# A gated cross-attention layer on eight cores: weight blocks loaded whole instead of in two halves

## The chip, the cores and the metric

One Trainium2 chip, all eight of its cores. Each core runs the same program on one of the eight batch elements, with its own copy of every weight in memory; nothing is exchanged between cores. The metric is the time on the device of the slowest core, in microseconds (us).

## The reference

Per batch element there are 128 tokens of width 512 (`x`), 128 context tokens of width 512 (`ctx`), a mask, and a position bias for each of 32 heads of width 128. All of it is float32.

```python
h_q = rmsnorm(layernorm(x)) * ln_weight @ w_q.T     # 32 heads x 128
h_k, h_v = ctx @ w_k.T, ctx @ w_v.T
score = softmax(where(m, h_q . h_k + position_bias, -inf))   # masked again after
x = x + tanh(g_xattn) * (layernorm(x) + (score . h_v) @ w_out.T)
n = layernorm(x)
x = x + tanh(g_ffn) * (n @ W_base.T + b_base + 2 * sum over the top 2 of 8 experts: weight_e * (n @ A_e.T) @ B_e.T)
```

The four attention weights have 4096 x 512 elements each and `W_base` 512 x 512: 33 MB of weights that are read once.

## The kernel before

**Blocks.** The heads are taken in eight groups of four. A group needs four blocks of weights, key, query, value and output, and each block is 128 partitions by 8 KB, that is 1 MB. `BLOCKS` lists the 33 blocks in the order in which they are loaded: key, query, value of group 0; then for each later group its key, query and value and the output block of the group before; at the end the output block of group 7 and the base weights. In memory a block lies contiguous, 128 rows of 8 KB, and a row holds four chunks of 2 KB, one for each 128 of the 512 contracted columns.

**Loading.** SyncE's queue (SP) issues every load in that order (`load`, from line 203). The blocks go round a ring of eight buffers, `raw`. Before a load into a used buffer SP waits until the block eight places earlier has been consumed. `LOADS` gives the transfers for a block: one for each of the first three, two for each of the other 30, so that these come as two halves of 512 KB, each 128 rows of 4 KB at a pitch of 8 KB. Each half has a semaphore of its own in `raw_in`. The bias of a group (256 KB) is issued behind its value block.

**Consuming.** `wait_loaded` (line 184) waits for the half that holds a piece; `PIECES` says into how many pieces the computation cuts a block (four for the first three blocks, two for the rest). Key blocks, and the query blocks of groups 0 to 2 and 7, are multiplied by TensorE in full float32 straight from `raw` (`stationary`, line 550; 32 matmuls for a block). Value, output and base blocks, and the query blocks of groups 3 to 6 (`TURNED`), are first split into two float32r parts, a piece at a time: ScalarE copies the upper part (`upper`, line 304, its activation on line 310), VectorE subtracts it from the raw value for the lower part (`lower_piece`, line 409, on line 411), and TensorE multiplies in three passes (`three_passes`, line 564). Split queries are copied to `q_sb` by ScalarE, transposed by TensorE and copied to `qt_sb` by VectorE.

**Order.** Every engine's order is written out by hand. In groups 3 to 6 ScalarE does, in this order (from line 356): upper part of the value block's first half; the copy of the keys (`kt_sb`); the copy of the transposed probabilities of the group before (`pt_sb`); the value block's second half; the copy of the queries (`q_sb`); the attention's upper part; the output block's two halves; the copy of the values; the four exponentials; the next query block's halves. TensorE does (from line 660): keys, transposes of the probabilities, queries, attention of the group before, transposes of the queries, values of the first half, scores, values of the second half, output of the group before. After group 7 comes a tail: the second layer norm, the router, the base product and the experts.

Of the kernel before, what the change touches and what calls it, by code (L numbers as in the profile page):

```python
# [16 lines left out]
DC = D // P  # L17
# [3 lines left out]
W = GH * P  # L21
# [11 lines left out]
BLOCKS = [(kind, 0) for kind in (KEY, QUERY, VALUE)]  # L33
# [7 lines left out]

QUARTERED = 3
PIECES = [4] * QUARTERED + [2] * (len(BLOCKS) - QUARTERED)

LOADS = [1] * QUARTERED + [2] * (len(BLOCKS) - QUARTERED)
RAW_RING = 8


# [15 lines left out]
def split_count(n, piece):  # L64

    return sum((k, i) <= (n, piece) and (k, i) not in UNSPLIT for k in SPLIT for i in range(PIECES[k]))


def flamingo_block(nc, x, ctx_t, mask, small, bias, w_k, w_q, w_v, w_o, w_base, w_lora, w_up, b_base, out):
    weights = {KEY: w_k, QUERY: w_q, VALUE: w_v, OUTPUT: w_o}  # L70
    stack = ExitStack()
    with stack:
        def sb(name, shape, dt=F32):
            return stack.enter_context(nc.sbuf_tensor(name, shape, dt))

        def sem(name):
            return stack.enter_context(nc.semaphore(name))
# [24 lines left out]
        raw = sb("raw", [P, RAW_RING, DC, W])  # L102
# [35 lines left out]
        ps_lora, ps_hwt, ps_y = ps_at, ps_pt, (ps_v, ps_s)  # L138

        ctx_in, x_in, small_in, mask_in = sem("ctx_in"), sem("x_in"), sem("small_in"), sem("mask_in")  # L140
        raw_in = [[sem(f"raw_in{n}_{i}") for i in range(2)] for n in range(RAW_RING)]
        bias_in = [sem(f"bias_in{n}") for n in range(2)]
        lora_in, up_in, bb_in = sem("lora_in"), sem("up_in"), sem("bb_in")

# [29 lines left out]
        def cols(k):  # L174
            return slice(P * k, P * k + P)

        def chunks(n, piece, pieces=PIECES):
            size = DC // pieces[n]
            return slice(size * piece, size * piece + size)

        def span(part):
            return slice(P * part[0], P * part[1])

        def wait_loaded(engine, n, piece):

            at = piece * LOADS[n] // PIECES[n]
            uses = [k for k in range(n % RAW_RING, n + 1, RAW_RING) if LOADS[k] > at]
            engine.wait_ge(raw_in[n % RAW_RING][at], 16 * len(uses))

        def raw_of(n, piece):  # L190
            return raw[:, n % RAW_RING, chunks(n, piece), :]
# [4 lines left out]
        def part_of(n, piece, part):  # L196
            return split[:, slot(n), part, chunks(n, piece), :]
# [2 lines left out]

        @block.sync
        def _(sp):
            def load(n, piece):
                kind, g = BLOCKS[n]
                own = chunks(n, piece, LOADS)
                before = n - RAW_RING
                if before >= 0 and piece == 0:
                    if before == AT[VALUE, 0]:

                        sp.wait_ge(block_used, before + 1)  # L210
                    elif before in SPLIT:

                        sp.wait_ge(lower_ok, split_count(before, PIECES[before] - 1))
                    else:

                        sp.wait_ge(block_used, before + 1)
                whole = w_base if kind == BASE else weights[kind][g]
                src = whole[:, W * own.start:W * own.stop].rearrange("p (c n) -> p c n", n=W)
                sp.dma_start(raw[:, n % RAW_RING, own, :], src).then_inc(raw_in[n % RAW_RING][piece], 16)  # L219

            def load_bias(g):
                if g >= 2:

                    sp.wait_ge(bm_ok, g - 1)
                sp.dma_start(bias_sb[:, g % 2, :, :], bias[g, :, :, :]).then_inc(bias_in[g % 2], 16)  # L225

            sp.dma_start(x_sb[:, :], x).then_inc(x_in, 16)
            sp.dma_start(ctx_raw[:, :, :], ctx_t).then_inc(ctx_in, 16)
            load(0, 0)
            sp.dma_start(small_sb[:, :], small).then_inc(small_in, 16)  # L230
            sp.dma_start(mask8[:, :], mask).then_inc(mask_in, 16)
            for n in range(1, len(BLOCKS)):
                for piece in range(LOADS[n]):
                    load(n, piece)
                kind, g = BLOCKS[n]
                if kind == VALUE:
                    load_bias(g)
                    if g == BB_WITH:
                        sp.dma_start(bb[:, :], b_base).then_inc(bb_in, 16)  # L239
            sp.dma_start(lora_w[:, :, :].rearrange("p c n -> p (c n)"), w_lora).then_inc(lora_in, 16)  # L240
            sp.dma_start(up_w[:, :], w_up).then_inc(up_in, 16)

            sp.wait_ge(y_ok, 1)
            sp.dma_start(out[:, HALVES[0]], y_sb[:, HALVES[0]]).then_inc(stored, 16)
            sp.wait_ge(stored, 16 * len(HALVES))
# [56 lines left out]
        @block.scalar  # L302
        def _(act):
            def upper(n, piece):
                wait_loaded(act, n, piece)
                at = SPLIT.index(n)
                if at >= SPLIT_RING and piece == 0:

                    act.wait_ge(block_used, SPLIT[at - SPLIT_RING] + 1)
                act.activation(part_of(n, piece, 0), raw_of(n, piece), ACT.Copy).then_inc(upper_ok, 1)  # L310

            def upper_block(n):
                for piece in range(PIECES[n]):
                    if (n, piece) not in UNSPLIT:
                        upper(n, piece)
# [229 lines left out]
        def _(pe):  # L545
# [4 lines left out]
            def stationary(kind, g):  # L550

                n = AT[kind, g]
                dst, tokens = (ps_q, xt) if kind == QUERY else (ps_k, ctx_raw)
                for c in range(DC):
                    if c % (DC // PIECES[n]) == 0:
                        wait_loaded(pe, n, c * PIECES[n] // DC)
                    if (kind, g) == (QUERY, 0):
                        pe.wait_ge(xt_ok[c // 2], c % 2 + 1)
                    for h in range(GH):
                        mm = pe.matmul(dst[:, cols(h)], raw[:, n % RAW_RING, c, cols(h)], tokens[:, c, :],  # L560
                                       start=c == 0 and h == 0, stop=c == DC - 1 and h == GH - 1, skip_group_check=True)
                mm.then_inc(block_used, 1)

            def three_passes(dst, left, right, first, last):
                for n, (a, b) in enumerate(((0, 0), (0, 1), (1, 0))):
                    mm = pe.matmul(dst, left[a], right[b], start=first and n == 0, stop=last and n == 2, skip_group_check=True)  # L566
                return mm

            def wait_split(n, c):
                if c % (DC // PIECES[n]) == 0:  # L570
                    pe.wait_ge(lower_ok, split_count(n, c * PIECES[n] // DC))

            def right(n, c):
                return split[:, slot(n), 0, c, :], split[:, slot(n), 1, c, :]

            def values(g, own):
                n = AT[VALUE, g]
                for c in own:
                    if (n, c * PIECES[n] // DC) in UNSPLIT:
                        wait_loaded(pe, n, c)  # L580
                        pe.matmul(ps_v[:, :], ctx_raw[:, c, :], raw[:, n % RAW_RING, c, :], start=c == 0, stop=False,
                                  skip_group_check=True)
                        continue
                    wait_split(n, c)
                    mm = three_passes(ps_v[:, :], (ctx_hl[:, 0, c, :], ctx_hl[:, 1, c, :]), right(n, c), c == 0, c == DC - 1)
                if c == DC - 1:
                    mm.then_inc(block_used, 1)
# [63 lines left out]
            for n in range(2):  # L651
                transposes(ps_xt[n], xs, xt_ps, PAIRS[n])
            pe.wait_ge(ctx_in, 16)
            stationary(KEY, 0)
            stationary(QUERY, 0)
            values(0, (0, 1))
            score_products(0)
            pe.wait_ge(ctx_lo_ok, 1)
            values(0, (2, 3))
            for g in range(1, G):  # L660
                stationary(KEY, g)
# [93 lines left out]
def build_program(shapes):  # L755

    nc = bass.Bass("TRN2", target_bir_lowering=False)
    args = {name: nc.dram_tensor(f"in_{name}", shape, dt, kind="ExternalInput").ap() for name, (shape, dt) in shapes.items()}
    args["out"] = nc.dram_tensor("out_y", (P, D), F32, kind="ExternalOutput").ap()
    flamingo_block(nc, **args)  # L760
    return nc
# [15 lines left out]
```

## Time and profile before

| what | value |
|---|---|
| time, median of 3 runs | 151.57 us (151.41 to 152.99) |
| time of the profiled execution | 150.59 us |
| span of its slowest core (core 6) | 149.1 us |
| spans of the other cores | 145.4 to 147.7 us |
| TensorE busy, core 6 | 136.5 us, 92% of the span |
| VectorE, ScalarE busy, core 6 | 89.6 us, 82.9 us |
| moved by DMA, core 6 | 38.48 MB, mean 258 GB/s |

The profile is of one execution on core 6, the slowest. A span runs from a core's first instruction to its last; the time of the execution is 1.5 us longer than the longest span. In rows of the trace, a name such as `raw<-in_w_v` reads "the tile `raw`, written from the value weights in memory", L310 is a line of the kernel, and times are microseconds from the start of the core's span.

### The profile page before, as it was taken

The page shows a single profiled execution, that of the slowest core. Times are in us where ns is not written, and L with a number is a line of the kernel's source. Part 1 is how long each engine was busy: PE and PEld are TensorE (multiplying, and loading weights), DVE is VectorE, ACT ScalarE, POOL GpSimd, SP SyncE. Part 2 cuts the span into 40 slices and gives each one's busy share as a digit, 9 for nine tenths or more (in the row PEclk, how much of TensorE's full clock was granted, in tenths as well). Part 3 has the DMA queues.
Part 4 walks back from the last instruction along what each step waited for, and adds up shares of the span by engine and source line. Part 5 has one row for each costly group of instructions (what it writes and reads, how often), then busy time and mean ns, then how long its engine had stood idle before and what let it go on. Part 6 is the DMA issues. An engine that isn't in the chain of part 4 may idle for free.

```text
span 149.1 us, 2669 instructions; the slowest of 8 cores (145.4 to 149.1 us)
## 1 busy us (share of the span) xinstructions
PE 136.5 (92%) x877; PEld 120.0 (80%) x877; DVE 89.6 (60%) x121; ACT 82.9 (56%) x161; POOL 19.1 (13%) x36
## 2 busy tenths in 40 slices
PE   6549999999999988999997999999999999989892
PEld 6439979996999877777966799889988999767781
DVE  0314034287409647598486949594879337869872
ACT  0514145672557447953767579648764477866310
POOL 2303020030003000280003000500020031000100
PEclk9999999999999999999999999999999999999999
DMA  3799999999999899999999999999999986100002
GB/s 96 184 324 322 239 317 314 373 173 275 339 380 242 269 320 357 269 265 322 381 283 287 339 350 264 290 350 361 320 331 342 320 312 266 77 0 4 0 0 70
DMA packets 11533, 38.48 MB, mean 258 GB/s; under 512 B 1536, under 2 KB 1792, under 8 KB 11136
## 3 DMA queue, kind: packets, MB, share of 16 engines
q1 hardware_dynamic: 11376, 38.18, 81.0%
q8 instruction: 7, 0.11, 0.3%
q10 hardware_dynamic: 144, 0.13, 0.3%
q14 instruction: 6, 0.05, 0.1%
HBM read 38.05 MB, written 0.26 MB: 257 GB/s over the span
## 4 chain that ended last, share of the span: by engine, by line
PE 38%; SPq 35%; DMA 15%; DVE 4%; issue 4%; ACT 2%; DVEq 0%; ACTq 0%
SPq L219 31%; PE bank L566 19%; DMA raw<-in_w_v 15%; PE bank L560 10%; PE bank L610 3%; PE bank L598 2%; PE bank L621 2%; DVE split L411 2%; SPq L239 2%; SPq L225 2%; ACT split L310 1%; PE bank L701 1%; DVE y_sb L542 1%; DVE x L495 1%; DVE qt_sb L472 0%
## 5 line engine op out<-in xcount | busy, mean ns | idle before, releaser
L411 DVE TENSOR_TENSOR split<-raw,split 128x1024 fp32r<-128x1024 f32 (+1 forms) x42 | 54.2, 1310 | 26.7 <-ACT split L310 26.6
L310 ACT ACTIVATE split<-raw 128x1024 fp32r<-128x1024 f32 (+1 forms) x42 | 43.0, 1035 | 12.8 <-DMA raw<-in_w_v 6.3
L560 PEld LDWEIGHTS bank<-ctx_raw,raw 128*128 128x128 f32 x256 | 31.6, 202 | 2.9 <-issue 2.3
L560 PE MATMUL bank<-ctx_raw,raw 128*128 128x128 f32 x256 | 31.8, 285 | 2.0 <-DMA raw<-in_w_k 2.0
L566 PE MATMUL bank<-split,ctx_hl 128*128 128x512 f32 x90 | 24.4, 408 | 0.0
L263 POOL TENSOR_TENSOR bm<-bias_sb,mneg 128x512 f32<-128x512 f32 x8 | 11.5, 1442 | 95.7 <-DMA bias_sb<-in_bias 95.7
L566 PE MATMUL bank<-split,at_hl 128*128 128x512 f32 x84 | 21.5, 396 | 0.7 <-DVE split L411 0.7
L327 ACT ACTIVATE p_sb<-p_sb,nmax 128x128 f32<-128x128 f32 x32 | 12.5, 391 | 12.6 <-DVE nmax L433 12.6
L566 PEld LDWEIGHTS bank<-split,at_hl 128*128 128x128 f32 x84 | 15.3, 188 | 5.1 <-issue 2.0
L566 PEld LDWEIGHTS bank<-split,ctx_hl 128*128 128x128 f32 x90 | 15.9, 189 | 2.8
L560 PE MATMUL bank<-xt,raw 128*128 128x128 f32 x128 | 14.9, 275 | 0.0
L560 PEld LDWEIGHTS bank<-xt,raw 128*128 128x128 f32 x128 | 14.6, 192 | 0.0
L566 PE MATMUL bank<-split,x_hl 128*128 128x512 f32 x48 | 12.2, 402 | 1.0 <-DVE split L411 1.0
L566 PEld LDWEIGHTS bank<-split,x_hl 128*128 128x128 f32 x48 | 8.7, 188 | 3.2 <-issue 1.4
L610 PEld LDWEIGHTS bank<-kt_sb,qt_sb 128*128 128x128 f32 x64 | 8.1, 191 | 2.2 <-issue 1.7
L440 DVE RECIPROCAL rinv<-sums 128x4 f32<-128x4 f32 (+1 forms) x9 | 1.6, 173 | 12.9 <-ACT p_sb L327 12.9
L621 PEld LDWEIGHTS bank<-pt_sb,v_sb 128*128 128x128 f32 x64 | 8.1, 191 | 1.4 <-issue 1.1
L621 PE MATMUL bank<-pt_sb,v_sb 128*128 128x128 f32 x64 | 8.8, 277 | 0.5 <-ACT pt_sb L319 0.5
L610 PE MATMUL bank<-kt_sb,qt_sb 128*128 128x128 f32 x64 | 8.7, 278 | 0.4 <-DVE qt_sb L472 0.4
L319 ACT ACTIVATE v_sb<-bank 128x512 f32<-128x512 f32 x8 | 4.7, 590 | 6.2 <-PE bank L566 6.2
L319 ACT ACTIVATE kt_sb<-bank 128x512 f32<-128x512 f32 x8 | 4.7, 587 | 5.7 <-PE bank L560 5.7
L443 DVE SCALAR_TENSOR_TENSOR p_sb<-p_sb,allowed,rinv 128x512 f32<-128x512 f32 (+1 forms) x9 | 6.2, 692 | 0.9
(92 smaller groups left out, 111.8 us busy)
## 6 DMA issues: line engine op xcount, KB each, us to landing
raw<-in_w_o SPq DMA_DIRECT2D x16, 512.0 KB, 19.5
raw<-in_w_k SPq DMA_DIRECT2D x14, 512.0 KB, 20.9
raw<-in_w_q SPq DMA_DIRECT2D x14, 512.0 KB, 20.6
raw<-in_w_v SPq DMA_DIRECT2D x14, 512.0 KB, 20.1
bias_sb<-in_bias SPq DMA_DIRECT2D x8, 256.0 KB, 19.6
raw<-in_w_k SPq DMA_DIRECT2D x1, 1024.0 KB, 8.0
raw<-in_w_q SPq DMA_DIRECT2D x1, 1024.0 KB, 10.5
raw<-in_w_v SPq DMA_DIRECT2D x1, 1024.0 KB, 13.3
```

Source lines behind the costliest of these rows:

```text
L219: sp.dma_start(raw[:, n % RAW_RING, own, :], src).then_inc(raw_in[n % RAW_RING][piece], 16)
L225: sp.dma_start(bias_sb[:, g % 2, :, :], bias[g, :, :, :]).then_inc(bias_in[g % 2], 16)
L263: pool.tensor_tensor(bm[:, g % 2, :, :], bias_sb[:, g % 2, :, :], spread, ALU.add).then_inc(bm_ok, 1)
L310: act.activation(part_of(n, piece, 0), raw_of(n, piece), ACT.Copy).then_inc(upper_ok, 1)
L319: act.activation(dst, src, ACT.Copy).then_inc(done, 1)
L327: last = act.activation(p_sb[:, cols(k)], p_sb[:, cols(k)], ACT.Exp, bias=nmax[:, k:k + 1], accum_out=sums[:, k:k + 1])
L411: ve.tensor_tensor(part_of(n, piece, 1), raw_of(n, piece), part_of(n, piece, 0).bitcast(F32), ALU.subtract).then_inc(lower_ok, 1)
L443: ve.scalar_tensor_tensor(own, own, allowed[:, 0:1], rinv[:, heads].unsqueeze(2).to_broadcast([P, part[1] - part[0], P]), ALU.mult, ALU.mu ...
L560: mm = pe.matmul(dst[:, cols(h)], raw[:, n % RAW_RING, c, cols(h)], tokens[:, c, :], start=c == 0 and h == 0, stop=c == DC - 1 and h == GH ...
L566: mm = pe.matmul(dst, left[a], right[b], start=first and n == 0, stop=last and n == 2, skip_group_check=True)
L610: last = pe.matmul(ps_s_of[n][:, cols(h)], qt_sb[:, cols(h)], kt_sb[:, cols(h)], start=True, stop=True)
L621: last = pe.matmul(ps_at_of[n][:, cols(h)], v_sb[:, cols(h)], pt_sb[:, cols(h)], start=True, stop=True)
```

## The change

`LOADS` goes away. Each block is one transfer of 1 MB in 128 rows of 8 KB with one semaphore for each buffer of the ring, and whoever needs any piece of a block waits for the whole block. The pieces of the computation, the order on every engine, the ring, the place of the bias and the split queries stay as they are. 30 transfers fewer are issued.

```diff
-LOADS = [1] * QUARTERED + [2] * (len(BLOCKS) - QUARTERED)
-        raw_in = [[sem(f"raw_in{n}_{i}") for i in range(2)] for n in range(RAW_RING)]
+        raw_in = [sem(f"raw_in{n}") for n in range(RAW_RING)]
...
-        def wait_loaded(engine, n, piece):
-            at = piece * LOADS[n] // PIECES[n]
-            uses = [k for k in range(n % RAW_RING, n + 1, RAW_RING) if LOADS[k] > at]
-            engine.wait_ge(raw_in[n % RAW_RING][at], 16 * len(uses))
+        def wait_loaded(engine, n):
+            engine.wait_ge(raw_in[n % RAW_RING], 16 * (n // RAW_RING) + 16)
...
-            def load(n, piece):
+            def load(n):
                 kind, g = BLOCKS[n]
-                own = chunks(n, piece, LOADS)
                 before = n - RAW_RING
-                if before >= 0 and piece == 0:
+                if before >= 0:
...
                 whole = w_base if kind == BASE else weights[kind][g]
-                src = whole[:, W * own.start:W * own.stop].rearrange("p (c n) -> p c n", n=W)
-                sp.dma_start(raw[:, n % RAW_RING, own, :], src).then_inc(raw_in[n % RAW_RING][piece], 16)
+                sp.dma_start(raw[:, n % RAW_RING, :, :], whole.rearrange("p (c n) -> p c n", n=W)).then_inc(raw_in[n % RAW_RING], 16)
...
             for n in range(1, len(BLOCKS)):
-                for piece in range(LOADS[n]):
-                    load(n, piece)
+                load(n)
...
             def upper(n, piece):
-                wait_loaded(act, n, piece)
+                wait_loaded(act, n)
...
                 for c in range(DC):
-                    if c % (DC // PIECES[n]) == 0:
-                        wait_loaded(pe, n, c * PIECES[n] // DC)
+                    if c == 0:
+                        wait_loaded(pe, n)
```

## Rows read from the trace of the kernel before

**Rows 1.** The profile's page: busy time, share of the span and instructions of TensorE.
```profile
PE 136.5 (92%) x877; PEld 120.0 (80%) x877; DVE 89.6 (60%) x121; ACT 82.9 (56%) x161; POOL 19.1 (13%) x36
```
**Rows 2.** Spans and granted clock of the cores: the fastest and the slowest.
```profile
core 4: 145.4 us, clock 1.000
...
core 6: 149.1 us, clock 1.000
```
**Rows 3.** DMA, core 6: busy tenths in 40 slices, packets, the queue, landings.
```profile
DMA  3799999999999899999999999999999986100002
...
DMA packets 11533, 38.48 MB, mean 258 GB/s; under 512 B 1536, under 2 KB 1792, under 8 KB 11136
...
raw<-in_w_v SPq DMA_DIRECT2D x14, 512.0 KB, 20.1
```
**Rows 4.** Chain that ended last, core 6, 52 to 88 us: start, duration, what.
```profile
52.45 0.02 SPq L216
...
56.20 22.19 DMA raw<-in_w_v
...
78.47 1.06 ACT split L310
...
81.59 0.69 DVE qt_sb L472
...
82.41 1.13 PE bank L610 x8
```
**Rows 5.** TensorE in order of time, core 6: start, duration, operation, [idle before <-releaser].
```profile
37.24 1.60 PE L566 MATMUL bank<-split,at_hl 128*128 128x512 f32 x6 [0.30 <-DVE split L411]
38.69 3.73 PE L560 MATMUL bank<-ctx_raw,raw 128*128 128x128 f32 x32
...
70.85 3.73 PE L560 MATMUL bank<-ctx_raw,raw 128*128 128x128 f32 x32
...
80.16 0.63 PE L598 MATMUL bank<-ident,q_sb 128*128 128x128 f32 x4 [0.80 <-ACT q_sb L319]
...
87.53 3.73 PE L560 MATMUL bank<-ctx_raw,raw 128*128 128x128 f32 x32
...
102.23 3.73 PE L560 MATMUL bank<-ctx_raw,raw 128*128 128x128 f32 x32
```
**Rows 6.** ScalarE in order of time, core 6: columns as for TensorE.
```profile
34.71 1.06 ACT L310 ACTIVATE split<-raw 128x1024 fp32r<-128x1024 f32 x1 [1.19 <-DMA raw<-in_w_o]
...
72.79 2.25 ACT L310 ACTIVATE split<-raw 128x1024 fp32r<-128x1024 f32 x2 [0.64 <-DMA raw<-in_w_q]
75.94 1.06 ACT L310 ACTIVATE split<-raw 128x1024 fp32r<-128x1024 f32 x1 [0.90 <-DMA raw<-in_w_v]
76.90 0.58 ACT L319 ACTIVATE kt_sb<-bank 128x512 f32<-128x512 f32 x1
77.38 0.59 ACT L319 ACTIVATE pt_sb<-bank 128x512 f32<-128x512 f32 x1
78.47 1.06 ACT L310 ACTIVATE split<-raw 128x1024 fp32r<-128x1024 f32 x1 [0.50 <-DMA raw<-in_w_v]
79.43 0.58 ACT L319 ACTIVATE q_sb<-bank 128x512 f32<-128x512 f32 x1
```
**Rows 7.** ScalarE, core 5, last group, in order of time.
```profile
118.59 1.06 ACT L310 ACTIVATE split<-raw 128x1024 fp32r<-128x1024 f32 x1 [4.15 <-DMA raw<-in_w_v]
...
120.51 1.06 ACT L310 ACTIVATE split<-raw 128x1024 fp32r<-128x1024 f32 x1
```
**Rows 8.** DMA packets, core 6: stretches 10 to 14, 18 to 25, 60 to 80 us.
```profile
DMA packets 174, 1.29 MB, mean 324 GB/s; under 512 B 16, under 2 KB 16, under 8 KB 16
...
DMA packets 618, 2.27 MB, mean 324 GB/s; under 512 B 64, under 2 KB 64, under 8 KB 618
...
DMA packets 1773, 6.05 MB, mean 302 GB/s; under 512 B 197, under 2 KB 197, under 8 KB 1771
```
**Rows 9.** DMA packets, core 4: stretches 8 to 14 and 20 to 30 us.
```profile
DMA packets 459, 1.97 MB, mean 328 GB/s; under 512 B 219, under 2 KB 219, under 8 KB 221
...
DMA packets 1021, 3.48 MB, mean 348 GB/s; under 512 B 110, under 2 KB 110, under 8 KB 1020
```

More of the change, by code:

```diff
@@ L175, in cols, with chunks @@
             return slice(P * k, P * k + P)
-        def chunks(n, piece, pieces=PIECES):
-            size = DC // pieces[n]
+        def chunks(n, piece):
+            size = DC // PIECES[n]
             return slice(size * piece, size * piece + size)
@@ L228, in _ @@
             sp.dma_start(ctx_raw[:, :, :], ctx_t).then_inc(ctx_in, 16)
-            load(0, 0)
+            load(0)
             sp.dma_start(small_sb[:, :], small).then_inc(small_in, 16)
@@ L579, in values @@
                     if (n, c * PIECES[n] // DC) in UNSPLIT:
-                        wait_loaded(pe, n, c)
+                        wait_loaded(pe, n)
                         pe.matmul(ps_v[:, :], ctx_raw[:, c, :], raw[:, n % RAW_RING, c, :], start=c == 0, stop=False,
```

## The prediction, made before the changed kernel ran

> **What bounds the kernel now.** I read the spans of the cores first, because the time is that of the slowest one. Core 6 needs 149.1 us and core 4, on the same program and at the same full clock, 145.4 [rows 2]: 3.7 us are lost on core 6 for a reason that is not in the instructions. The page's busy times come next. TensorE is busy for 136.5 us of core 6's span [rows 1], so there is little slack: whatever holds it up is nearly always paid. The DMA view shows the other resource near its limit: from 6 us to about 120 us the DMA engines are busy for nine tenths or more of almost every slice, and a half block lands a median of 20.1 us after its issue [rows 3]. Its issue is therefore not what it is late for; it stands in a queue that never runs dry.
>
> The chain of waits says where the two meet on core 6. Up to 78.4 us it is made of SP's issues and one value transfer; from there it is a piece of ScalarE's splitting, VectorE's copy of the queries, and then TensorE to the tail [rows 4]. In TensorE's order of time a group of the split-query kind takes 16.68 us from key block to key block where it waits (70.85 to 87.53) and 14.70 us where it doesn't (87.53 to 102.23) [rows 5]. So until about 82 us late weights set the pace of this core, and behind that its matrix products do. ScalarE's order of time names the transfers: it waits for the second half of group 0's output block (34.71), for both halves of group 4's value block (75.94 and 78.47), and for group 4's queries (72.79) [rows 6].
>
> **What the change moves, part by part.**
>
> *The issue.* 30 issues on SP fall away. SP is far ahead of the landings, and its waits for a free buffer are 0.02 us, one of them at 52.45 [rows 4]; the cover is the 20 us queue. Nothing gained, and nothing lost as long as the queue holds more than one block.
>
> *The rate.* The first three blocks already come in rows of 8 KB, so the trace has the new transfer, though only early. Of core 6's packets 397 are not under 8 KB [rows 3], which is 3 x 128 and a few others: the rows really travel whole. Between 10 and 14 us, nearly all 8 KB rows, core 6 gets 324 GB/s; between 18 and 25 us, 4 KB halves, again 324; between 60 and 80 us, 302 [rows 8]. Core 4 gets 328 with 8 KB rows and 348 with halves [rows 9]. So 8 KB against 4 KB is 328/348 = 0.94 at the worst and 324/302 = 1.07 at the best. Halves run from about 18 us; the transfer that sets the pace lands at 78.4, 60.4 us later. The bounds of this term at that point are therefore 60.4 x 0.06 = 3.6 us later and 60.4 x 0.07 = 4.2 us earlier. I take zero, by the nearest pair: the same core, adjacent stretches, 324 and 324.
>
> The Trainium skill, "DMA: Bandwidth & Descriptors", Rules for kernel authors, asks for transfers of at least 1 MiB for the highest bandwidth, and its fit under Anatomy of one DMA charges each transfer about 2.0 us fixed. By that as an estimate 512 KB would take 3.2 us and 1 MB 4.4 us, and loading would gain some 2 us a block. That would need the fixed part to stand between transfers; the queue with engines nine tenths busy [rows 3] speaks against it, and it is a rival below.
>
> *The wait, split blocks.* This is the term that I expect to pay. A first half can no longer be worked on while the second one travels. At the transfer that sets the pace, group 4's values, ScalarE did this before: first half at 75.94, keys' copy at 76.90, probabilities' copy at 77.38, then from 78.47, when the second half was there, its splitting, and the queries' copy at 79.43; TensorE went on at 80.16 [rows 5, 6]. Now the first half too starts at 78.47, with both copies queued behind it on ScalarE. In front of the second half's splitting stand 0.96 us (75.94 to 76.90), 0.48 (76.90 to 77.38) and about 0.48 more for the second copy by the same step. Sum 1.92 us: the queries' copy starts at 81.35 and TensorE's transposes at 82.08. Attention, which needs the probabilities' copy, waits for it too, but is over before that. VectorE's subtraction of the two halves moves along and keeps its place ahead of the copy of the transposed queries.
>
> Where an output block sets the pace, the price is smaller. For group 0's, the second half reached ScalarE at 34.71, and TensorE began that half at 37.24 and was through at 38.69 [rows 5, 6]. With the whole block at 34.71, the first half is ready when the second used to be, so another 38.69 - 37.24 = 1.45 us of matmuls stands behind it. These prices don't add up: the loads arrive by the DMA's clock, so a core that was made late by one block finds the next ones less late, and the largest lateness is paid once.
>
> *The wait, keys and direct queries.* TensorE waits for the whole block at its first chunk instead of for half. At most half of the 3.57 us that such a block takes is lost, 1.8 us, and nothing if the block was there. Group 4's keys at 70.85 had no wait; the query half behind them in the queue arrived by 72.79, so a wait of up to some 1.9 us can appear at 70.85. It comes ahead of the value block that sets the pace in the same group, which arrives at the same time either way, so it costs nothing on top.
>
> *The last group.* On every core the value block of group 7 is awaited; on core 5 its first half started at 118.59 after 4.15 us of waiting, its second without a wait at 120.51 [rows 7]. Waiting for the whole puts the first up to 1.92 us later. On core 6, already later by then, that has slack; on a core without earlier waits it is what is late next, and it gives such cores nothing to 1.9 us.
>
> **The sum.** The slowest core pays 1.45 us (an output block) to 1.92 us (a value block); which block it is differs from execution to execution. I take the middle, 1.7 us, with no change of the rate. The profiled execution's 150.59 us becomes 152.3. The median of the runs is 0.98 us above that execution, so against it: 151.57 + 1.7 = 153.3 us.
>
> **The rivals.**
>
> *The faster stream repays the wait, no change.* If 8 KB rows travel 1% to 3% faster, the pacing block lands 0.6 to 1.8 us earlier and nearly all of the 1.7 us comes back: 151.5 to 152.7 us. For it: half as many packets for the same bytes. Against it: 324 and 324 [rows 8]. A variant that gives the same is that the second half lands hardly later than the first; the 2.53 us between 75.94 and 78.47 speaks against it.
>
> *The faster stream wins.* One mechanism: in the queue each row costs a fixed time that is now paid half as often. It decides from 1.92 / 60.4 = 3.2% upwards, at the value blocks of groups 3 and 4. At the best ratio, 1.07, the block lands 4.2 us earlier; the gain can't pass core 6's whole loss of 3.7 us, less what the last group then costs (up to 1.9 us): 149.8 us or a little under. The skill's rule of 1 MiB would end here. For it is 302 GB/s in 60 to 80 us, against it core 4's 348 [rows 8, 9].
>
> *The stream slows down.* At 3% less, the pacing block lands 1.8 us later and the wait is paid as well: 151.57 + 1.7 + 1.8 = 155.1 us. For it only core 4's pair of rows.
>
> That the change doesn't do what it says, rows of 8 KB cut up again on the way, is excluded by the 397 packets.
>
> **How the numbers follow.** About 1%, 1.5 us, is what a measurement of this kernel can tell from no change: below 150.05 counts as faster, above 153.09 as slower. The forecast gets 0.40, with a range of its own of 152.5 to 153.8 us; the stream that repays 0.31; the stream that wins 0.18; the slower stream 0.11. The predicted time is the forecast's, 153.3. A small part of the forecast lies below 153.09 and goes to no change: faster 0.18, same 0.38, slower 0.44. The range leaves out about half of the winning stream and half of the slow one: 150.0 to 155.2 us.
>
> **What would show it.** Packets under 8 KB must fall by the 30 x 256 halves, from 11136 to about 3456. If the forecast is right, the slow core's ScalarE waits for a value block and then splits its halves with the two copies between them, the queries' copy starts about 2.9 us after that block's arrival instead of 1.0, the value block of group 4 still lands near 78 us, and the GB/s of 60 to 80 us stay at 300 to 330. If that block lands by 76.5 us, the stream is faster and one of the two rivals holds; if core 6's waits vanish and the spans of all cores draw together at 145 to 146 us, it has won. If TensorE stands at key blocks for over 2 us, or the GB/s fall below 295, the slower stream holds. The prediction is wrong in its main term if the slow core's value block is on time and the time is still longer.

## The result, and the profile after

The changed kernel takes 147.82 us (median of 4, 147.28 to 148.25), before beside it 151.79 us (median of 4): a ratio of 0.9724 with a 95% interval of 0.966 to 0.9788. That is 4.0 us faster, where 1.7 us slower was forecast, and below the range of 150.0 to 155.2. On other chips before itself was quicker, 149.5 to 149.65 us, and the change worth less: 0.9872 (0.9821 to 0.9923) in the last comparison. Ratios, and times given for single executions, leave out executions in which the cores of a die ran at a lower clock.

The spans of four cores of the changed kernel:

```profile
core 0: 146.2 us, clock 1.000
...
core 2: 145.0 us, clock 1.000
...
core 4: 144.9 us, clock 1.000
...
core 6: 145.3 us, clock 1.000
```

Core 4 has hardly moved, core 6 has come down from 149.1 to 145.3 [rows 2], and the slowest span is now 146.2. Most of the gain is the loss of the late core, and the time is now set by what all cores share. The page of the changed kernel (core 0): busy times, DMA slices, packets, the chain's shares, and the group of ScalarE's splitting with its idle time and releaser at the end:

```profile
PE 136.1 (93%) x877; PEld 121.5 (83%) x877; DVE 87.3 (60%) x121; ACT 81.2 (56%) x161; POOL 19.8 (14%) x36
...
DMA  4999999999999999999999999999999980000002
GB/s 97 223 265 323 334 309 337 313 347 320 322 322 341 316 309 338 345 341 311 310 365 338 329 332 336 341 338 316 341 295 344 350 284 14 2 0 4 0 0 72
DMA packets 7213, 38.48 MB, mean 263 GB/s; under 512 B 1056, under 2 KB 1312, under 8 KB 2976
...
PE 78%; DVE 6%; DMA 6%; ACT 4%; issue 3%; SPq 1%; DVEq 0%; ACTq 0%
...
L303 ACT ACTIVATE split<-raw 128x1024 fp32r<-128x1024 f32 (+1 forms) x42 | 41.3, 1030 | 0.0
```

TensorE holds 78% of the chain. On this core ScalarE no longer waits for weights; on cores 4 and 6 it waits once, for 0.9 and 0.6 us at 29 us, and on the others never. The loading ends all at once: the busy share falls from 9 to 8 to 0, where it crumbled through 8, 6 and 1 before [rows 3]. From the fourth slice to the 32nd the GB/s stay between 295 and 365.

ScalarE in order of time on core 6 at the same place as [rows 6] (start, duration, operation, count):

```profile
69.39 2.94 ACT L303 ACTIVATE split<-raw 128x1024 fp32r<-128x1024 f32 x3
72.78 0.60 ACT L312 ACTIVATE kt_sb<-bank 128x512 f32<-128x512 f32 x1 [0.45 <-PE bank L553]
73.75 1.06 ACT L303 ACTIVATE split<-raw 128x1024 fp32r<-128x1024 f32 x1
```

The first row is both halves of group 4's queries and the first half of its values, back to back. The third of the three starts some 2 us after the first, at about 71.3 us, so the whole value block was there by then; before, its second half came at 78.4 [rows 4]. That is 7 us earlier or more. From key block to key block this group takes 14.68 us on core 6 instead of 16.68; the next group, which didn't wait, took 14.70 before [rows 5]. TensorE's rows:

```profile
68.95 3.73 PE L553 MATMUL bank<-ctx_raw,raw 128*128 128x128 f32 x32
...
83.63 3.73 PE L553 MATMUL bank<-ctx_raw,raw 128*128 128x128 f32 x32
```

SP's waits on core 0 (waiter, releaser, us in total, times, longest):

```profile
SPq L211 <- PE bank L553: 49.6, 10, 7.2
...
SPq L208 <- DVE split L404: 26.4, 12, 3.8
```

SP, which never waited for a buffer beyond 0.02 us [rows 4], now does so 22 times at these two lines, for 76 us in total. That alone does not say that the loads run further ahead, as SP's issues have become shorter too. Those of the output blocks, before on core 6 and after on core 0 (count, shortest, median and longest in ns, first and last start in us):

```profile
L219 SPq DMA_DIRECT2D raw<-in_w_o x16: 612/1427/3956, 10.7 to 108.3; - x16
...
L213 SPq DMA_DIRECT2D raw<-in_w_o x8: 327/328/647, 8.7 to 103.1; - x8
```

Before, the 63 issues of weights on core 6 took 96.0 us in total: SP was held in its issues. The 33 on core 0 after take 14.3 us, and SP stands at the ring instead. And the stretches of [rows 8] again, 10 to 14, 18 to 25 and 60 to 80 us on core 6:

```profile
DMA packets 202, 1.29 MB, mean 322 GB/s; under 512 B 45, under 2 KB 45, under 8 KB 45
...
DMA packets 336, 2.30 MB, mean 329 GB/s; under 512 B 37, under 2 KB 37, under 8 KB 61
...
DMA packets 1032, 6.64 MB, mean 332 GB/s; under 512 B 115, under 2 KB 115, under 8 KB 259
```

The early stretches are as they were (324 and 324), as the prediction had it; the late one has gone from 302 to 332 GB/s, up 10%. Something spoils the loads of before only as time goes on.

What that is shows in a record of the trace that none of the views prints. The semaphore of each transfer rises 16 times by one, and the core has 16 DMA engines; I read each rise as one engine's share of the transfer having landed, so that each transfer has 16 completion times. The spread from the first of them to the last, averaged over the transfers that land in a stretch and over the cores (in brackets the lowest and highest core), and when the last load lands:

```
us                  landing 15-30     50-70             90-110              last load lands
before              2.4 (1.9-2.8)     7.4 (5.0-9.4)     11.0 (9.6-12.9)     127.8 to 130.6
after               2.3 (1.4-3.6)     2.9 (2.1-4.0)      3.2 (2.2-4.5)      121.3 to 122.5
```

Before, the 16 engines drift apart, by 11 us at 100 us; after, they stay about 3 us apart. A load is there only when its last engine is. At the transfer that set the pace on core 6, the second half of group 4's values, the 16 shares landed from 68.4 to 78.4 us; after, those of the whole block land from 66.1 to 69.9 us. So three questions are left: what the coarser wait costs by itself, what lets the engines drift, and whether the finer wait would still be worth having without the drift.

### The profile page after: what moved, and what is told of

Read it like the earlier page. It is cut to its first block, busy times and chain, and to the rows that moved or that the text cites. A ratio compares the mean times of both kernels' runs of the same rounds, so it can differ in the third digit from the quotient of the medians.

```text
span 146.2 us, 2623 instructions; the slowest of 8 cores (144.9 to 146.2 us)
## 1 busy us (share of the span) xinstructions
PE 136.1 (93%) x877; PEld 121.5 (83%) x877; DVE 87.3 (60%) x121; ACT 81.2 (56%) x161; POOL 19.8 (14%) x36
## 2 busy tenths in 40 slices
DMA packets 7213, 38.48 MB, mean 263 GB/s; under 512 B 1056, under 2 KB 1312, under 8 KB 2976
## 4 chain that ended last, share of the span: by engine, by line
PE 78%; DVE 6%; DMA 6%; ACT 4%; issue 3%; SPq 1%; DVEq 0%; ACTq 0%
PE bank L559 33%; PE bank L553 29%; DMA raw<-in_w_k 6%; PE bank L614 5%; PE bank L603 4%; PE bank L591 4%; DVE split L404 4%; ACT split L303 2%; PE bank L574 1%; ACT p_sb L320 1%; PE bank L694 1%; DVE y_sb L535 1%; DVE x L488 1%; DVE nmax L426 0%; PE bank L710 0%
## 5 line engine op out<-in xcount | busy, mean ns | idle before, releaser
L404 DVE TENSOR_TENSOR split<-raw,split 128x1024 fp32r<-128x1024 f32 (+1 forms) x42 | 51.7, 1271 | 21.1 <-ACT split L303 21.1
L303 ACT ACTIVATE split<-raw 128x1024 fp32r<-128x1024 f32 (+1 forms) x42 | 41.3, 1030 | 0.0
L553 PEld LDWEIGHTS bank<-ctx_raw,raw 128*128 128x128 f32 x256 | 32.6, 207 | 2.2 <-issue 1.7
L553 PE MATMUL bank<-ctx_raw,raw 128*128 128x128 f32 x256 | 32.9, 291 | 1.3 <-DMA raw<-in_w_k 1.3
L256 POOL TENSOR_TENSOR bm<-bias_sb,mneg 128x512 f32<-128x512 f32 x8 | 10.4, 1299 | 84.9 <-DMA bias_sb<-in_bias 84.9
L559 PE MATMUL bank<-split,at_hl 128*128 128x512 f32 x84 | 20.9, 394 | 0.0
L415 DVE TENSOR_TENSOR at_hl<-bank,at_hl 128x512 fp32r<-128x512 f32 (+1 forms) x9 | 5.6, 625 | 2.8 <-ACT at_hl L312 2.8
```

Source lines behind the costliest of these rows:

```text
L256: pool.tensor_tensor(bm[:, g % 2, :, :], bias_sb[:, g % 2, :, :], spread, ALU.add).then_inc(bm_ok, 1)
L404: ve.tensor_tensor(part_of(n, piece, 1), raw_of(n, piece), part_of(n, piece, 0).bitcast(F32), ALU.subtract).then_inc(lower_ok, 1)
L415: ve.tensor_tensor(at_hl[:, 1, own], ps_at_of[n][:, own], at_hl[:, 0, own].bitcast(F32), ALU.subtract).then_inc(at_lo_ok, 1)
```

## The experiments

All were timed beside before on one chip per set. The spread is given as above, for landings at 15 to 30, 50 to 70 and 90 to 110 us.

**The wait alone.** The loads of before, and every user of a block waits for both halves:

```diff
-            at = piece * LOADS[n] // PIECES[n]
-            uses = ...
-            engine.wait_ge(raw_in[n % RAW_RING][at], 16 * len(uses))
+            for at in range(LOADS[n]):
+                uses = ...
+                engine.wait_ge(raw_in[n % RAW_RING][at], 16 * len(uses))
```

> The loads of before (two halves of 512 KB), but whoever needs a piece of a block waits for both halves. It measures the wait alone. By the term of the prediction 1.45 to 1.92 us on top of before: about 153.5 us, ratio 1.010 to 1.013. If the landing of the second half is hardly later than the first one's, nothing: 151.8 us. If the coarser wait itself were what keeps the loads together, it would be faster, as after: 147.8 us.

Measured: 150.63 against 149.49 us, ratio 1.0113 (1.0068 to 1.0158). By the ratio that is 1.7 us (1.0 to 2.4), by the medians 1.1 us. The group of ScalarE's splitting, and the GB/s of the 40 slices, which are those of halves as in before:

```profile
L310 ACT ACTIVATE split<-raw 128x1024 fp32r<-128x1024 f32 (+1 forms) x42 | 42.0, 1032 | 16.0 <-DMA raw<-in_w_v 8.0
...
GB/s 105 203 320 318 235 317 331 357 185 293 340 391 226 274 350 331 267 257 353 382 293 318 330 327 269 307 369 319 323 333 345 326 287 223 64 0 7 0 0 71
```

The term of the sum that I expected to pay, 1.45 to 1.92 us, is there, and its size agrees within what the run can tell. The spread is that of before (2.3, 7.4, 10.4), so the coarser wait is not what keeps the engines together. The GB/s have dips about a group apart, to 235, 185, 226, 257 and 269, that after doesn't have.

**One transfer, but in rows of 4 KB.** After, with a gap of 64 bytes behind each half of a row in the buffer, so that a row can't be written in one piece:

```diff
-        raw = sb("raw", [P, RAW_RING, DC, W])
+        raw = sb("raw", [P, RAW_RING, 2, 2 * W + 16])
...
-                sp.dma_start(raw[:, n % RAW_RING, :, :], whole.rearrange("p (c n) -> p c n", n=W))...
+                sp.dma_start(raw[:, n % RAW_RING, :, 0:2 * W], whole.rearrange("p (h n) -> p h n", h=2))...
...
```

> After, one transfer of 1 MB a block from the same rows of memory, but the buffer has a gap in the middle of each row, so that each row of 8 KB is moved as two rows of 4 KB. Theory R (long rows are what speeds the loads up): as before with the coarser wait, 151.5 to 154 us, completions of one transfer on the 16 DMA engines spread over 8 us or more from 70 us on. Theory T (one transfer instead of two is what counts): as after, 147.8 us, spread 2 to 4.5 us. Theory Q (the loads drift when SP runs into a full DMA queue, whatever the reason): as before if SP's issues take 1 us and more, as after if SP waits for buffers instead.

Measured: 147.73 against 149.49 us, ratio 0.9877 (0.9847 to 0.9907), spread 2.7, 3.0, 3.0. The packets of its slowest core:

```profile
DMA packets 11437, 38.48 MB, mean 263 GB/s; under 512 B 1056, under 2 KB 1312, under 8 KB 11424
```

All packets but 13 are under 8 KB, and still the engines stay together and the time is that of after. Long rows are not the cause; theory R falls.

**Two transfers of 64 partitions, rows of 8 KB.** After, with both transfers of a block counting on its one semaphore:

```diff
-            engine.wait_ge(raw_in[n % RAW_RING], 16 * (n // RAW_RING) + 16)
+            engine.wait_ge(raw_in[n % RAW_RING], 32 * (n // RAW_RING) + 32)
...
-                sp.dma_start(raw[:, n % RAW_RING, :, :], ...).then_inc(raw_in[n % RAW_RING], 16)
+                for part in (slice(0, P // 2), slice(P // 2, P)):
+                    sp.dma_start(raw[part, n % RAW_RING, :, :], whole[part, :]...).then_inc(raw_in[n % RAW_RING], 16)
```

> After, but each block in two transfers of 512 KB again, of 64 partitions each, in rows of 8 KB; whoever needs a piece waits for both. Theory R (long rows): as after, 147 to 148.5 us, spread of the completions 2 to 4.5 us. Theory T (number of transfers): as before with the coarser wait, 151.5 to 154 us. Theory Q: as after, if SP waits for buffers and not in its issues.

Measured: 199.44 us, ratio 1.3511 (1.3351 to 1.3672), which no theory had. The GB/s of the 40 slices:

```profile
GB/s 123 205 219 216 217 214 219 209 216 231 219 211 219 219 226 214 192 229 219 220 200 222 224 222 204 221 219 229 206 227 232 227 222 226 236 202 38 3 0 54
```

The rate is flat at about 217 from the second slice on, two thirds of before's, with a spread of 2.2 to 2.9 us over 16 completions. As both count on one semaphore, the 32 completions of a block are the safer measure, and their spread grows only from 4.6 to 5.8 us. So this is another limit, which came with transfers over half of the partitions; what sets it isn't shown, and the run doesn't decide between the theories. The Trainium skill, "DMA: Bandwidth & Descriptors", The descriptor swizzle, has partitions 0 to 63 of a transfer over 128 written through the even ports of the on-chip memory and the others through the odd ones. The Trainium skill, "DMA: Bandwidth & Descriptors", Specifications, gives 435 GB/s as the ceiling of the 16 ports; for eight of them that makes 217.5 GB/s as an estimate. The measured rate agrees with that estimate, but no run here looks at the ports.

**A shorter ring.** Before with `RAW_RING = 6`.

> Before with a ring of 6 buffers instead of 8: rows of 4 KB in two transfers, but SP is held back by the buffers and so can have less in the queue. Theory Q (a full queue lets the engines drift): the spread of the completions falls to 2 to 5 us, SP's issues become short, and the time falls to 147 to 150 us. Theories R and T: the spread still grows towards 10 us, and with less loaded ahead the time rises, to 152 to 156 us.

Measured: 149.94 against 149.49 us, ratio 1.003 (0.9989 to 1.0072), spread 2.4, 7.5, 9.2. SP's waits on its slowest core:

```profile
SPq L216 <- PE bank L560: 34.3, 10, 6.4
...
SPq L213 <- DVE split L411: 17.8, 10, 3.7
```

SP is held back by the buffers as it is in after, and its issues of weights take 42.5 us in total instead of 96.0, but the engines drift all the same. The full queue is not the cause; theory Q falls. The time didn't rise, against what R and T said.

What is left between the kernel with 4 KB rows in one transfer, which doesn't drift, and before, which does: two transfers instead of one (T), or the addresses (M). A half of 128 rows of 4 KB at a pitch of 8 KB reads every other 4 KB piece of its block.

**The changed kernel again**, as the measure of this set.

> The changed kernel once more, beside the next three on one chip. All theories: about 147.8 us; it gives the three their measure, since before needed 151.8 us where it was first timed and 149.5 us beside the first experiments.

Measured: 147.07 and 148.11 us, before 149.65; spread 2.0, 2.5, 2.7.

**Halves that lie apart.** Before with two transfers and the fine wait, each half contiguous in memory; only the layout of the weights and the source differ, and the first three blocks have their old layout in an array of their own:

```diff
-                whole = w_base if kind == BASE else weights[kind][g]
-                src = whole[:, W * own.start:W * own.stop].rearrange("p (c n) -> p c n", n=W)
+                    whole = w_base if kind == BASE else weights[kind][g]
+                    src = whole[piece].rearrange("p (c n) -> p c n", n=W)
...
+        shared[name] = np.moveaxis(w.reshape(w.shape[:-1] + (2, W * DC // 2)), -2, -3)
```

> Before, two transfers of 512 KB a block and its early first halves, but the two halves of a block lie apart in memory, each one contiguous (rows of 4 KB at a pitch of 4 KB); the first three blocks as before. Theory M (what spreads the DMA engines is that a half reads every other 4 KB of memory): the spread stays at 2 to 5 us, the loads run as in after, and with no coarse wait the time is at or below that of after, 145.5 to 147.8 us. Theory T (two transfers instead of one): spread 8 to 12 us and the time of before.

Measured: 147.38 us, ratio 0.9854 (0.9802 to 0.9905), spread 2.4, 2.7, 2.7.

**Halves with rows 12 KB apart.** Before, but each row of 8 KB has 4 KB behind it that nobody reads; the first three blocks as they were:

```diff
-                whole = w_base if kind == BASE else weights[kind][g]
+                whole = w_first[n] if n < QUARTERED else w_base if kind == BASE else weights[kind][g]
...
+        w = shared[name]
+        shared[name] = np.concatenate([w, w[..., :W * DC // 2]], axis=-1)
```

> Before, two transfers a block in rows of 4 KB, but the rows lie 12 KB apart in memory instead of 8 KB, so that a half no longer reads only even or only odd 4 KB pages; it still reads with gaps. Theory M in the narrow form (even and odd pages): spread 2 to 5 us, time 145.5 to 148 us. Theory M in the wide form (any gaps), and theory T: spread 8 to 12 us, time of before.

Measured: 147.28 us, ratio 0.9855 (0.9798 to 0.9911), spread 2.4, 2.8, 3.5. Packets, then the splitting on its slowest core:

```profile
DMA packets 11533, 38.48 MB, mean 264 GB/s; under 512 B 1536, under 2 KB 1792, under 8 KB 11136
...
L310 ACT ACTIVATE split<-raw 128x1024 fp32r<-128x1024 f32 (+1 forms) x42 | 41.3, 1030 | 0.0
```

Packet for packet these are the transfers of before [rows 3]: as many, as long, in the same halves. Moving the rows from a pitch of 8 KB to one of 12 KB is enough to stop the drift and to bring all of the gain that the change has on this chip. Theory T falls, and gaps in general are not the cause either. Theory Q falls once more: SP's issues of weights still take 66.7 us in total here, without drift.

**Whole blocks with rows 16 KB apart.** After, but each row of 8 KB has 8 KB behind it that nobody reads; the first three blocks as they were:

```diff
-                whole = w_base if kind == BASE else weights[kind][g]
+                whole = w_first[n] if n < QUARTERED else (w_base if kind == BASE else weights[kind][g])[:, 0:W * DC]
...
+        w = shared[name]
+        shared[name] = np.concatenate([w, w], axis=-1)
```

> After, one transfer of 1 MB a block in rows of 8 KB, but the rows lie 16 KB apart in memory instead of 8 KB, so that a block reads every other 8 KB (the first three blocks as they were). Theory M: the spread grows beyond 5 us and the time rises, to 149 to 154 us, as it has the coarse wait as well. Theory T: as after, 147.8 us, spread 2 to 5 us.

Measured: 146.88 us, ratio 0.9824 (0.9761 to 0.9888), spread 2.4, 3.3, 3.3. Here I had put theory M too wide: every other 8 KB does no harm. What harms is narrower, 4 KB out of every 8.

**One transfer that reads every other 4 KB.** After, with each row of a block laid out as two pieces of 4 KB with 4 KB between them:

```diff
+                    dst = raw[:, n % RAW_RING, :, :].rearrange("p (h c) n -> p h (c n)", h=2)
+                    src = whole[:, :, 0, :]
...
+        w = w.reshape(w.shape[:-1] + (2, 1, W * DC // 2))
+        shared[name] = np.concatenate([w, w], axis=-2)
```

> After, one transfer of 1 MB a block, but each row of 8 KB lies in memory as two pieces of 4 KB with 4 KB between them, so that a block is read in rows of 4 KB from every other 4 KB page, as a half is in before (the first three blocks as they were). Theory M (every other 4 KB page is what spreads the DMA engines): although it is one transfer a block, the spread grows to 8 to 12 us, and with the coarse wait the time is above before's, 150.5 to 154 us against about 149.6 for before. Theory T (two transfers) and any theory of gaps in general: as after, 147 to 148 us, spread 2 to 5 us.

Measured: 201.13 us (median of 6, 185.5 to 202.54), where before took 148.92 to 164.06 us on this chip; the cores differ too much within an execution (164.2 to 199.9) for a ratio. The last load lands at 143.5 to 178.5 us, 127.8 to 130.6 in before. Spread 3.0, 5.0, 10.0. The GB/s of the 40 slices, each 5 us here:

```profile
GB/s 144 250 323 291 169 162 268 155 170 171 183 279 157 170 169 217 268 157 175 177 322 213 151 198 311 279 220 260 307 213 236 227 255 204 146 46 0 3 0 52
```

With one transfer a block and the order of after, this read pattern alone brings the drift, and much more than I expected: while the first three blocks are read in rows of 8 KB the rate is 323 and 291, then it lies between 155 and 183 in 12 of the next 16 slices, about half. It comes back to 270 to 320 for a slice now and then, oftener late, when the engines have drifted far apart. The rows lie 16 KB apart as in the run above, which lost nothing, so the larger distance is not the cause.

**Is the fine wait worth anything without the drift?** The changed kernel and the one with contiguous halves, side by side once more:

> The changed kernel, as the measure for the next one: 147.0 to 148.1 us, ratio to before about 0.985.

> The kernel with two contiguous halves a block and the early wait for the first half, once more, to see whether the finer wait is worth anything on top of after. If the wait still costs what it costs on the loads of before (1.13%), it is 1.7 us under after. If the loads now arrive ahead of their use, the wait costs nothing, and the two are within 0.5 us, about 147.4 us.

Measured: ratios 0.9872 (0.9821 to 0.9923) and 0.9859 (0.9809 to 0.9909); the lowest executions are 147.37 and 147.26 us. That is no difference within the intervals of about 0.8 us either way. The wait that costs 1 to 2 us on the loads of before costs nothing that these runs can show once they arrive early. No variant beat the changed kernel by more than the intervals. All of this accounts for the 1.2 to 1.8% that the change and its relatives gained on these chips; why before was some 2 us slower on the first chip, and the change worth that much more there, was not looked into.

## Why the prediction was wrong, point by point

**What bounds the kernel: right in part.** Late weights on the slow core were the loss, 3.7 us, and core 6 got 3.8 us back. But I took the DMA's total rate for what made them late. That was a part of it (302 against 332 GB/s); the rest was one step further: the last of 16 engines, behind the first by 11 us at 100 us. The busy tenths of [rows 3] hide it: they read 9 while the engines were that far apart. The tail of that row, 8, 6, 1, was the sign: engines that finish at different times.

**The rate: this step failed.** I took zero, from 324 and 324 GB/s in two adjacent early stretches [rows 8], with bounds of 4.2 us earlier and 3.6 later. At 10 to 25 us the engines had not drifted yet (spread 2.4 us), so the pair was the nearest in time and core, and the wrong one for a transfer that lands at 78 us. The third row of the group, 302 GB/s, held the answer and I used it only as an end of the range. Even that bound was short: the value block was there 8.5 us sooner (69.9 instead of 78.4), since a load waits for its last engine and not for the mean rate.

**The wait: right in size, wrong in its condition.** 1.45 to 1.92 us were forecast on late loads; measured there were 1.7 us by the ratio and 1.1 by the medians. In the changed kernel hardly anything is late, and the wait costs nothing that the last two runs can show.

**The issue: right that nothing came of it, but SP was not free before.** I read only its waits for buffers, 0.02 us, and not that its issues of weights took 96.0 us in total. In the changed kernel it stands 76 us at the buffers instead. The kernel with rows 12 KB apart keeps all the issues of before and has the gain, so their number is not what cost the time.

**The packets.** 2976 under 8 KB, not 3456: besides the 7680 halves' rows and the 3840 that replace them, the 30 transfers saved take 30 x 16 completion packets with them, 480, which I hadn't counted.

**The rivals.** The stream that wins is what happened, and got 0.18. Its signs are there: group 4's value block by 71.3 us, where 76.5 was the mark, and spans drawn together at 144.9 to 146.2. Its mechanism, a fixed time for each row paid half as often, is not the cause: rows of 4 KB do as well. Its floor of about 149.8 us was too high because I let the last group go on paying up to 1.9 us. The Trainium skill's rule of 1 MiB, cited there, pointed the right way for this pair of kernels, but transfers of 512 KB give the same time as soon as their rows lie otherwise. The 2.0 us cited beside it are from a fit in the Trainium skill for transfers that GpSimd issues; here SP issues them.

What stays open: why 4 KB out of every 8 is slow. Rates of about half suggest that such a read meets only part of the memory at a time, and that engines apart from each other meet different parts, so that the drift is both a cost and a relief; that is argued, not shown. A plain split into even and odd 4 KB would not be enough for it: in the run with one transfer every block is read in the same 4 KB of every 8 of its array, however far the engines are apart, and single slices still came back to 322 GB/s. The Trainium skill, "DMA: Bandwidth & Descriptors", Latency and other measured facts, reports such a loss for row pitches from 512 KiB up, with lock-stepped streams on the same channels as an inference, and padding by a few KiB as the remedy. Here a pitch of 8 KB with rows of 4 KB shows it, and 4 KB of padding removed it.

## What to carry to other kernels

When a block is cut in two along its rows, look at the addresses that each half reads, and lay the halves apart in memory or pad the rows; here the change that seemed to be about the size of a transfer was about its pitch. Compare DMA rates in the stretch in which the load is late, not where the two forms happen to stand side by side, and look at how the DMA's busy share ends: a ragged tail was the sign here that loads waited for their slowest engine. And price a wait together with the lateness of what it waits for: 1 to 2 us here where the load is late, nothing measurable where it is early.

## What the runs showed of the hardware that I had not expected

Sixteen DMA engines with the same work drifted 11 us apart within 100 us when they read 4 KB out of every 8 KB in halves, and stayed within 3.5 us at pitches of 4 and 12 KB for rows of 4 KB and 8 and 16 KB for rows of 8 KB. Reading only every other 4 KB in one transfer brought a core's rate from about 320 down to about 160 GB/s for long stretches. Two transfers over 64 partitions each moved at about 217 GB/s, where one over 128 moved at about 330.
